# An expert layer's indirect transfers: in runs, or spread over the columns of TensorE's work

**Profile.** How to read it: one execution, slowest core, us unless ns; L and a number is a source line. 1 busy time by engine, 2 the same in 40 slices (tenths; PEclk the granted TensorE clock), 3 DMA queues, 4 the chain that set the end, 5 groups by cost and what they waited for, 6 DMA issues and landing times.

```text
span 6463.5 us, 82470 instructions; the slowest of 8 cores (6092.0 to 6463.5 us)
## 1 busy us (share of the span) xinstructions
PE 4530.8 (70%) x27898; PEld 2718.8 (42%) x27898; DVE 992.5 (15%) x4682; ACT 1752.6 (27%) x5405; POOL 1033.8 (16%) x1119
## 2 busy tenths in 40 slices
PE   5412212634564475614899999989999989899999
PEld 2100101212222232213566666565656665666565
DVE  1211211033223314423000000000000000000000
ACT  3212212234444434312222222222222222222222
POOL 0000000000000000003000003333333333333332
PEclk9655555855675585556999999999999999999999
DMA  9999999950000000093111114323132323414100
GB/s 142 114 118 118 116 119 115 114 73 30 24 17 25 26 17 20 24 213 123 50 45 45 50 50 143 118 68 138 46 126 68 120 67 108 147 35 151 31 11 1
DMA packets 189794, 511.13 MB, mean 79 GB/s; under 512 B 104654, under 2 KB 105278, under 8 KB 166736
## 3 DMA queue, kind: packets, MB, share of 16 engines
q0 software_dynamic: 135712, 379.61, 31.8%
q1 hardware_dynamic: 53680, 126.26, 6.0%
HBM read 1113.04 MB, written 225.59 MB: 207 GB/s over the span
## 4 chain that ended last, share of the span: by engine, by line
PE 59%; another core or an unknown queue 10%; DVE 8%; ACT 8%; issue 7%; DMA 7%; DVEq 1%; ACTq 0%; SPq 0%; POOL 0%; POOLq 0%
PE ph L1052 25%; PE po L1065 24%; PE ps_mm L464 3%; DMA vmeans<-vm_stage 3%; PE ps_mm L552 3%; ACT ascr L308 3%; ACT aiscr L310 2%; DVE negmax L389 2%; DVE aiT_sb L408 1%; DMA acc<-x2d 1%; DVE recipA L393 1%; PE ps_mm L475 1%; DMA x_ln<-x 1%; ACT h_sb L767 1%
## 5 line engine op out<-in xcount | busy, mean ns | idle before, releaser
L1052 PE MATMUL ph<-xT,w1b 128*128 128x256 bf16 x14080 | 1658.7, 281 | 206.9 <-ACT h_sb L767 149.0
L1052 PEld LDWEIGHTS ph<-xT,w1b 128*128 128x128 bf16 x14080 | 1404.2, 101 | 446.3 <-issue 237.6
L1065 PE MATMUL po<-w2b,h_sb 128*128 128x512 bf16 x7040 | 1541.4, 380 | 59.0 <-issue 58.4
L767 ACT ACTIVATE h_sb<-ph,b1g 128x256 bf16<-128x256 f32 x1248 | 575.2, 473 | 1924.9 <-PE ph L1052 1771.2
L1065 PEld LDWEIGHTS po<-w2b,h_sb 128*128 128x128 bf16 x7040 | 689.2, 98 | 890.2 <-issue 75.9
L442 PE MATMUL ps_tr<-ident_sb,xn_sb 128*128 128x128 bf16 x256 | 51.4, 255 | 771.0 <-ACT ln1T L265 715.7
L668 POOL DMA_INDIRECT w1b<-w1s,widx x312 | 310.9, 997 | 1168.7 <-PE ph L1052 1102.0
L525 PE MATMUL ps_tr<-ident_sb,an_scr 128*128 128x128 bf16 x512 | 135.0, 264 | 448.3 <-DVE aiT_sb L408 432.1
L767 ACT ACTIVATE h_sb<-ph,bs1Ts 128x256 bf16<-128x256 f32 x512 | 242.1, 473 | 707.4 <-PE ph L1052 707.4
L668 POOL DMA_INDIRECT w2b<-w2s,widx x312 | 308.5, 989 | 767.5 <-PE po L1065 749.9
L442 PEld LDWEIGHTS ps_tr<-ident_sb,xn_sb 128*128 128x128 bf16 x256 | 24.2, 102 | 799.1 <-issue 792.7
(11 more groups left out here) (155 smaller groups left out, 3819.0 us busy)
## 6 DMA issues: line engine op xcount, KB each, us to landing
w1s<-w POOLq DMA_DIRECT2D x64, 1024.0 KB, 39.8
w2s<-w POOLq DMA_DIRECT2D x64, 1024.0 KB, 39.8
acc<-x2d SPq DMA_DIRECT2D x64, 512.0 KB, 5.8
x_ln<-x SPq DMA_DIRECT2D x32, 512.0 KB, 6.5
x_res<-x SPq DMA_DIRECT2D x32, 512.0 KB, 5.4
x2d<-xo_sb SPq DMA_DIRECT2D x32, 512.0 KB, 2.9
out<-acc SPq DMA_DIRECT2D x32, 512.0 KB
w1b<-ws POOLq DMA_DIRECT2D x8, 1024.0 KB, 47.5
```

Source lines behind the costliest of these rows:

```text
L767: en.activation(b.h_sb[:, hc, :], b.ph[n % 3][:, 0:IT], AF.Gelu, bias=bias, scale=1.0).then_inc(s.a_h, 1)
L1052: ins = en.matmul(b.ph[n % 3][:, 0:IT].rearrange("p (k t) -> p k t", k=2), b.w1b[:, j, fc * 512 + (hc % 4) * 128:fc * 512 + (hc % 4 + 1) * ...
L1065: ins = en.matmul(b.po[2 * k + hf][:], b.h_sb[:, hc, k * 128:(k + 1) * 128], b.w2b[:, j, (hc % 4) * E + hf * HF:(hc % 4) * E + (hf + 1) * HF],
```

**Old kernel.**

| | before |
|---|---|
| median of 3 runs | 6574.77 us (6451.8 to 6656.7) |
| the profiled execution's own time | 6465.07 us |
| its span on the slowest core, core 1 | 6463.5 us |
| spans of cores 0 to 3 | 6348.5 to 6463.5 us, clock 0.800 to 0.807 |
| spans of cores 4 to 7 | 6092.0 to 6113.8 us, clock 0.812 to 0.814 |
| busy on core 1: TensorE, ScalarE, GpSimd, VectorE | 70%, 27%, 16%, 15% of the span |
| first-layer matmuls of the items (L1052) | 1658.7 us busy, 206.9 us idle before them |
| second-layer matmuls (L1065) | 1541.4 us busy, 59.0 us idle before them |
| busy in 4600 to 4800 us, core 1: TensorE, granted clock | 180.06 us, 0.94 |
| busy in 4600 to 5000 us, core 5: TensorE, granted clock | 400.00 us, 1.00 |

**Task.**

```python
logits = xf @ gate_w + gate_b                       # xf: 4096 x 1024 per core
top_w, top_i = jax.lax.top_k(logits, 2)
gw = jax.nn.softmax(top_w, axis=-1)
combine = (gw[:, :, None] * jax.nn.one_hot(top_i, 8)).sum(axis=1)
for e in range(8):
    h = jax.nn.gelu(xf @ w1[e] + b1[e], approximate=False)          # hidden 4096
    out = out + combine[:, e:e + 1] * (h @ w2[e] + b2[e])
shared = jax.nn.gelu(xf @ ws1 + bs1, approximate=False) @ ws2 + bs2
```

**Modification.** GpSimd's helpers issue one transfer a call in place of a pair. Over an item's 32 columns GpSimd now waits for every second column, and issues there: scatters of the item before at columns 2 and 6, gathers of the input after next at 10 and 14, the bias at 18, gathers of the sums at 22 and 26, and, as before, a piece of the first layer's weights at every fourth. Each of the 64 table scatters gets a wait of its own: 16 to an item, one to two columns, from the second item on. The second layer's pieces are issued as before.

```diff
     for c in range(C):
         for k in range(2):
+
+            m = 2 * c + k
+            pl.wait_ge(s.p_ph, NHC * (1 + m // 16) + 2 * (m % 16) + 1)
             en.indirect_dma_start(
                 out=t.tab[:, :], ...
-    def gather_x(it):
+    def gather_x(it, k):
...
-        for k in range(2):
-            en.indirect_dma_start(
-                out=b.xg[:, 2 * p + k, :], out_offset=None, in_=t.ln2d[:, :], ...
+        en.indirect_dma_start(
+            out=b.xg[:, 2 * p + k, :], out_offset=None, in_=t.ln2d[:, :], ...
...
     for it in range(NSH - 2, NIT):
         nxt = it + 1 >= NSH and it + 1 < NIT
-        if it + 2 < NIT:
-            gather_x(it + 2)
-        if nxt:
-            gather_b1(it + 1)
-        if it > NSH:
-            scatter_acc(it - 1)
-        for j in range(4):
-            if nxt:
-                pl.wait_ge(s.p_ph, NHC * it + 4 * j + 4)
-                load_w(it + 1, j, b.w1b, t.w1s, s.d_w1)
-        if it >= NSH:
-            gather_acc(it)
-        for j in range(4, 8):
-            if nxt:
-                pl.wait_ge(s.p_ph, NHC * it + 4 * j + 4)
-                load_w(it + 1, j, b.w1b, t.w1s, s.d_w1)
+        for hc in range(2, NHC + 1, 2):
+            pl.wait_ge(s.p_ph, NHC * it + hc)
+            if hc in (2, 6) and it > NSH:
+                scatter_acc(it - 1, hc // 4)
+            if hc in (10, 14) and it + 2 < NIT:
+                gather_x(it + 2, (hc - 10) // 4)
+            if hc == 18 and nxt:
+                gather_b1(it + 1)
+            if hc in (22, 26) and it >= NSH:
+                gather_acc(it, (hc - 22) // 4)
+            if hc % 4 == 0 and nxt:
+                load_w(it + 1, hc // 4 - 1, b.w1b, t.w1s, s.d_w1)
         for j in range(8):
             if nxt:
                 pl.wait_ge(s.p_g2, 8 * it + j + 1)
                 load_w(it + 1, j, b.w2b, t.w2s, s.d_w2)
-    scatter_acc(NIT - 1)
+    for k in range(2):
+        scatter_acc(NIT - 1, k)
```

More of the change, by code:

```diff
@@ L648, in gather_x @@
             pl.wait_ge(s.p_xt, 2 * (r - 1))
-        for k in range(2):
-            en.indirect_dma_start(
[L651 to L654, removed]
+        en.indirect_dma_start(
+            out=b.xg[:, 2 * p + k, :], out_offset=None, in_=t.ln2d[:, :],
+            in_offset=bass.IndirectOffsetOnAxis(ap=b.tok[:, 2 * r + k:2 * r + k + 1], axis=0),
+            bounds_check=r_tok, oob_is_err=False,
+        ).then_inc(s.d_xg[p], 16)
     def gather_b1(it):
@@ L672, in load_w, with gather_acc @@
         ).then_inc(sem[j], 16)
-    def gather_acc(it):
+    def gather_acc(it, k):
         r = it - NSH
@@ L681, in gather_acc @@
             pl.wait_ge(s.d_sc[1 - p], 32 * ((r - 1) // 2 + 1))
[L682 to L689, removed]
+        en.indirect_dma_start(
+            out=b.acc[:, 2 * p + k, :], out_offset=None, in_=t.out[:, :],
+            in_offset=bass.IndirectOffsetOnAxis(ap=b.tok[:, 2 * r + k:2 * r + k + 1], axis=0),
+            bounds_check=r_tok, oob_is_err=False,
+        ).then_inc(s.d_ac[p], 16)
@@ L690, in scatter_acc @@
+    def scatter_acc(it, k):
         r = it - NSH
         p = it % 2
[L692 to L697, removed]
+        pl.wait_ge(s.v_ev, 4 * it + 2 * (k + 1))
+        en.indirect_dma_start(
+            out=t.out[:, :], out_offset=bass.IndirectOffsetOnAxis(ap=b.tok[:, 2 * r + k:2 * r + k + 1], axis=0),
+            in_=b.acc[:, 2 * p + k, :], in_offset=None, bounds_check=r_tok, oob_is_err=False,
+        ).then_inc(s.d_sc[p], 16)
```

**Forecast.** The prediction took the slowest core to bound the kernel, losing 71 us once and 289 us over routed items, together 360 us; with 300 us of it gone, 6463 - 300 gives about 6,165 us, 8 times in 10 between 6,090 and 6,380.

**Outcome.** The kernel now needs 5.1% less time.

The changed kernel took 6184.7 us (median of 4 runs, 6126.85 to 6306.66) beside 6520.94 us for the kernel before (4 runs, 6451.8 to 6656.7). The ratio is 0.9488, with a 95% interval of 0.9438 to 0.9538: faster by about 5%. Now and then a disturbance of one die lengthens an execution, whatever the kernel; the ratios here leave those out, the medians do not.

A forecast was written before the change was run, and what follows sets the result against it.

The forecast's parts named there:

- The path: Slowest cores: core 1 ends 363 us after core 5 on the same work; what slow cores lose is the path.
- The two places: Behind GpSimd's back-to-back transfers: 71 us once in the table's second-layer pass, 7.4 us in each of 39 routed items, 289 us.
- 300 of 360 us: Whole kernel: most of the slow cores' 360 us loss goes, 6463 - 300, with core 5's 6,100 us as floor.
- The strongest way to the other side: Routed items: transfers need over 1.75 us, half the columns at lower clock, 14 us an item; about 6,650 us; slower: chance 0.04.

**Why the prediction was right.**

The main cause: on cores 0 to 3, GpSimd's indirect transfers issued one right behind the other hold up ScalarE and TensorE, and the gaps that the change puts between them end that. On core 1 a routed item went from 64.22 to 56.50 us, 38 x 7.72 = 293 us over the routed phase, and the second-layer pass behind the table scatters from 99.6 to 27.8 us, 72 us. Together that is 365 us of the 378 us by which core 1 became shorter; of the other 13, 7 lie ahead of that pass (it began at 2994.2 us in place of 3001.5), where the two kernels do the same. The kernel went from 6465.07 to 6126.85 us in the profiled executions, 0.9488 of before (0.9438 to 0.9538).

**The path was read rightly from the difference of the cores.** The prediction took the 363 us by which core 5 ended before core 1, with the same work in the same order, as the loss. It was: in the kernel before a routed item took 64.22 us on core 1 and 56.45 us on cores 4 to 7, and after the change it takes 56.50 us on core 1. Cores 0 to 3 now end at 6085.5 to 6110.6 us, cores 4 to 7, which did not become faster, at 6106.6 to 6125.3 us.

**The two places and their sizes held.** The prediction took 7.4 us from each routed item (4.7 us for two waits of TensorE behind the transfers, and 2.7 us for 32 matmuls at 193 ns in place of 110) and 71 us once from the table. Measured were 7.7 us (5.1 us of waits an item, and 2.6 us left for the lower clock, an estimate by difference) and 72 us. That its 360 us met the 363 us so closely is in part luck: it read one item, which took 65.35 us, 8.9 more than on cores 4 to 7, and left out a third wait there of 0.81 us behind a second run, of four transfers. With only the table scatters put back in a run, the pass behind them took 118 us and the kernel 0.9641 of before; with only the items' transfers put back in runs, 0.9911. The two gains alone, 3.6% and 0.9%, make the 5.1% within their intervals.

**How much of it would go was sized too low.** The prediction let 300 of 360 us go, since it was not known whether a gap of 1.75 us is enough. In the profiled run of the new kernel it was: TensorE on core 1 waited 1.4 us in all from 3,000 us on, where in the kernel before it waited 149.0 us for ScalarE's first-layer output alone. That term, 60 us kept for a remainder, was the one that was off; the slowest core is now core 7 at 6125.3 us, where TensorE waited for 0.3 us from 3,000 us on in the kernel before and for 11.5 us now. That 6,165 us comes near the median of 6184.7 us is luck: two of the four runs took 6126.85 and 6130.35 us.

**The order was not the reason, the gaps were.** In the new order with the gaps taken out, runs of four behind every eighth column, the kernel took 0.9623 of before (0.9571 to 0.9674), its profiled run was 79 us longer than the new kernel's, and an item on core 3 lost 2.7 us. Runs of seven cost more than their share for two reasons. Their waits are longer: behind seven extra empty transfers TensorE waited 0.88 and 2.69 us, behind four 1.37 us. And the clock falls: over the stretch it was 0.94 in the mean with those seven and 1.00 with those four. In the routed item that the prediction read, TensorE waited 2.74 us, did eight matmuls and waited 1.96 us, and the granted clock over the next 32 matmuls was 0.59, most of them at the lower level of 1.2 GHz (193 ns a matmul of 256 columns against 111). The waits of up to 1.4 us behind runs of four left it at 1.00. The Trainium skill, page "TensorE: Matmul & The Clock Gate", section "Part 1: The HAM clock gate (the "warmup" mystery)", describes a gate that halves the array's clock after idleness and gives it back under load; the granted clock and the matmul times here agree.

**The strongest way to the other side, columns stalling lightly throughout, did not come in the new kernel's profiled run, but it did elsewhere.** It would have needed more than 1.75 us for a transfer on the slow cores. The kernel before needed about 1.4 us for each of the 64 scatters by the end of TensorE's stall. The margin is thin: with the table back in a run the stall on core 1 lasted to 3118.8 us from a first issue at 3013.1 us, 1.65 us each. In the run with extra transfers core 1 lost 3 to 5 us in each of the four items that carry the table scatters at every column or second column, ahead of any extra one, and its routed items, issued as in the new kernel, took 59.3 us in place of 56.5, some 106 us over the phase. That is a light form of that other side, at the full clock; why it came in that run and not in the other is not known.

**It is the transfers in a row, not the rows they move.** Runs of transfers with all indices out of bounds, which move no rows, cost core 3 5.5 us for seven and 14.5 us for fourteen; the same runs with 128 bytes a row cost 7.6 and 16.6 us. GpSimd's rows have a median of 0.997 us in both. The Trainium skill, page "Perfetto Trace Analysis", section "DMA Instruction — SWDGE (GPSIMD)", says that such a row ends when the last descriptor is written and not when the data has moved; these equal durations agree.

What stays open is by what way transfers in a row hold up the other engines (GpSimd's issuing or the transfers' packets), and why they do so on cores 0 to 3 and hardly on 4 to 7. The trace names no engine for ScalarE's longest waits: they stand as "remote" or as issue. Every run here was profiled, so whether the stall needs the profiler is not shown either.

**What to carry to other kernels.**

Where the cores do equal work and one group ends later, compare the same item on an early and a late core before looking for a cause in the work: here 64.22 us against 56.45 us gave the loss. When an engine idles for nothing that the profile names, look at what GpSimd issues just then: here fifteen transfers of an item about 1.75 us apart cost next to nothing in the new kernel's profiled run (2.8 us an item on one core in another run), runs of four some 0.7 us each in the routed items, and a run of seven over 5 us, on half of the cores. The gaps were made by waits on a counter of TensorE, the engine to be protected, so they grow when it slows down; on cores 4 to 7, which had nothing to gain, an item took at most 0.3 us longer (56.45 us before, 56.66 to 56.75 us in that run).

**What the runs showed of the hardware.**

- Indirect transfers that move no rows stall the other engines about as much as those that move rows: 14 of them cost 14.5 us on core 3, 14 gathers of 128 bytes a row 16.6 us.
- The stall follows the cores: behind one and the same run of 14 empty transfers, core 3 lost 14.5 us and core 1 20.9 us, core 4 nothing (256 matmuls in 28.11 us). Cores 4 to 7 are not wholly free of it: with the 64 table scatters back in a run, core 4 lost 12.6 us in the item behind that pass.
- TensorE stalls by the single matmul, also where it waits for no other engine: in the table's run one second-layer matmul started every 2.9 us on core 1 in the kernel before, and every 3.4 us with only the table scatters put back.
- In the second layer, where ScalarE is not on the path, 20 transfers cost core 3 11.7 us; in the first layer, where TensorE and ScalarE hand over every column, 24.2 us.
